# Summing results by accumulating transfers from GpSimd in place of VectorE additions

**Trace summary.** How to read it: one execution, slowest core, us unless ns; L and a number is a source line. 1 busy time by engine, 2 the same in 40 slices (tenths; PEclk the granted TensorE clock), 3 DMA queues, 4 the chain that set the end, 5 groups by cost and what they waited for, 6 DMA issues and landing times.

```text
span 1600.2 us, 15402 instructions
## 1 busy us (share of the span) xinstructions
PE 1471.0 (92%) x4560; PEld 839.7 (52%) x4560; DVE 1428.4 (89%) x1097; ACT 485.8 (30%) x513; POOL 1013.5 (63%) x642
## 2 busy tenths in 40 slices
PE   0168999999999999999999999999999999999999
PEld 0024555565555555565555655555555655556555
DVE  0247999989999899999999899998999999998996
ACT  0012333333332333233332323333332332333232
POOL 7778888888888778685868868686786830000000
PEclk9989999999999999999999999999999999999999
DMA  3676778967777767776787676767777666775520
GB/s 96 128 160 158 187 174 200 232 138 175 168 170 167 187 169 163 170 166 152 175 188 190 145 169 164 174 162 180 173 166 178 150 162 159 184 191 143 118 59 0
DMA packets 112621, 255.68 MB, mean 160 GB/s; under 512 B 23667, under 2 KB 54108, under 8 KB 112566
## 3 DMA queue, kind: packets, MB, share of 16 engines
q1 hardware_dynamic: 92132, 249.68, 63.6%
q0 software_dynamic: 20416, 5.43, 3.8%
q10 hardware_dynamic: 18, 0.01, 0.0%
HBM read 236.40 MB, written 18.62 MB: 159 GB/s over the span
## 4 chain that ended last, share of the span: by engine, by line
PE 67%; DVE 18%; issue 8%; POOL 2%; DMA 2%; SPq 1%; ACT 0%; DVEq 0%; POOLq 0%; ACTq 0%
PE acc L762 39%; DVE prod L548 9%; PE acc L772 9%; PE acc L768 8%; PE acc L769 8%; DVE low L568 6%; POOL emb L370 2%; PE ps_m L796 2%; DMA shift_x<-x_dram 1%; DVE cur L614 1%; PE ps_m L788 1%; PE ps_m L786 1%; SPq L247 1%; DVE cur L619 1%; PE ps_m L803 0%
## 5 line engine op out<-in xcount | busy, mean ns | idle before, releaser
L370 POOL DMA_INDIRECT emb<-in_tbl,ids_now x624 | 1005.0, 1611 | 282.4 <-issue 187.2
L762 PE MATMUL acc<-prod,w_sb 128*128 128x512 f32 (+1 forms) x2056 | 941.7, 596 | 33.9 <-DVE prod L558 18.9
L548 DVE TENSOR_TENSOR prod<-tile_x,tile_h 128x1280 f32<-128x1280 f32 x512 | 739.0, 1490 | 59.9 <-PE acc L772 32.8
L485 ACT ACTIVATE high<-prod 128x1024 fp32r<-128x1024 f32 (+1 forms) x318 | 363.7, 1144 | 934.7 <-PE acc L772 673.6
L762 PEld LDWEIGHTS acc<-prod,w_sb 128*128 128x128 f32 (+1 forms) x2056 | 389.1, 190 | 406.4 <-issue 365.7
L568 DVE TENSOR_TENSOR low<-prod,high 128x1024 fp32r<-128x1024 f32 (+1 forms) x318 | 423.4, 1332 | 1.5 <-ACT high L485 1.5
L768 PE MATMUL acc<-high,w_high 128*128 128x512 f32 (+1 forms) x700 | 403.7, 577 | 0.0
L542 DVE TENSOR_TENSOR prod<-shift_x 117x1536 f32<-117x1536 f32 x127 | 256.8, 2023 | 30.6 <-PE acc L772 27.4
L769 PE MATMUL acc<-high,w_low 128*128 128x512 f32 (+1 forms) x700 | 275.7, 394 | 0.0
L772 PE MATMUL acc<-low,w_high 128*128 128x512 f32 (+1 forms) x700 | 221.7, 405 | 39.0 <-DVE low L568 38.3
L768 PEld LDWEIGHTS acc<-high,w_high 128*128 128x128 f32 (+1 forms) x700 | 132.1, 189 | 93.0 <-issue 71.5
(11 more groups left out here) (50 smaller groups left out, 208.0 us busy)
## 6 DMA issues: line engine op xcount, KB each, us to landing
tile_x<-x_dram SPq DMA_DIRECT2D x160, 512.0 KB, 9.3
shift_x<-x_dram SPq DMA_DIRECT2D x480, 156.0 KB
tile_h<-h_dram SPq DMA_DIRECT2D x128, 512.0 KB, 7.6
emb<-in_tbl,ids_now POOLq DMA_INDIRECT x624, 2.4
h_dram<-next_h SPq DMA_DIRECT2D x32, 256.0 KB, 4.9
x_dram<-emb_t SPq DMA_DIRECT2D x30, 256.0 KB, 2.5
x_dram<-emb_t SPq DMA_DIRECT2D x32, 56.0 KB, 2.1
w_sb<-in_w SPq DMA_DIRECT2D x1, 704.0 KB, 7.8
```

What stands on the lines that cost most here:

```text
L370: nc.gpsimd.indirect_dma_start(out=emb[:, p, f * DIM:(f + 1) * DIM], out_offset=None, in_=tables[f], in_offset=bass.IndirectOffsetOnAxis(a ...
L485: nc.scalar.activation(high[0:rows, part, 0:slab.split, :], prod[0:rows, slot, tiles, :], ACT.Copy).then_inc(high_made, 1)
L548: last = nc.vector.tensor_tensor(prod[:, slot, :, piece:piece + PIECE], tiles[:, :, cols], h[:, u:u + 1, cols].broadcast_to([PART, XT, PIE ...
L762: last = nc.tensor.matmul(acc, w, prod[0:rows, slot, c, :], start=slab.first and c == 0, stop=slab.last and not slab.split and c == many - 1)
```

**Old kernel.**

- median of 3 runs: 1601.79 us (1601.15 to 1603.61)
- the profiled execution: time, span: 1602.04 us, 1600.2 us
- busy, share of the span: TensorE 92%, VectorE 89%, ScalarE 30%, GpSimd 63%
- VectorE, 250 to 1460 us: the eight sums of 13 blocks (lines 614, 586, 619, 591, 624, 599, 631, 607): 15.9 + 9.0 + 9.0 + 5.5 + 5.5 + 3.8 + 3.8 + 3.7 = 56.2 us
- GpSimd, 250 to 1460 us: gathers: 476, mean 1.70 us; idle 0.30 us between two
- GpSimd, 0 to 150 us (VectorE busy 52.95 us): 110 instructions, 115.91 us, mean 1.05 us
- median time from issue to landing: `h_dram` store of 256 KB 4.9 us, `x_dram` store of 56 KB 2.1 us, `tile_x` load of 512 KB 9.3 us

**Reference program.**

```python
e = jnp.stack([tbl_0[ids[:, 0]], ..., tbl_38[ids[:, 38]]], axis=1)      # 2048 x 39 x 16
z0 = jnp.einsum('bid,bjd->bdij', x0, x0).reshape(B, D, F0 * F0)
cur0 = jax.nn.relu(jnp.einsum('bdk,kl->bld', z0, W0))                   # 128 channels
next_h, direct0 = jnp.split(cur0, 2, axis=1)
z1 = jnp.einsum('bid,bjd->bdij', x0, next_h).reshape(B, D, F0 * Fk)
cur1 = jax.nn.relu(jnp.einsum('bdk,kl->bld', z1, W1))
z = jnp.sum(jnp.concatenate([direct0, cur1], axis=1), axis=-1)          # 2048 x 192
h = jnp.concatenate([z, dense_ctx], axis=1)
h = jnp.maximum(h @ W_top1 + b_top1, 0.0)
h = jnp.maximum(h @ W_top2 + b_top2, 0.0)
y = h @ W_top3
```

**Patch.** VectorE's additions go. ScalarE writes the odd half of layer 1 to a tile of its own, `cur1_odd`. The sums over halves and dimensions are ten transfers of a block that add to their destination in SBUF (eight that add, two that copy to `feat_a` and `feat_b`), five in a chain for `cur1` and five for `direct`. GpSimd issues them between the gathers, after the fields listed in `CUR1_AT` and `DIRECT_AT`; each waits for the one before it in its chain. The relus that write `direct` and `cur1` anew now wait for the last transfer of the chain. The perceptron's parts come four, four and two steps later.

```diff
+STAGES = 5
+CUR1_AT, DIRECT_AT = [24, 26, 28, 30, 32], [24, 26, 28, 36, 38]
...
+            def add_direct(b, stage):
+                at = b % 2 * PART
+                to = feat_b[0:HALF, at:at + PART]
+                if stage == 0:
+                    pool.wait_ge(cur0_ready, 2 * b + 2)
+                    pool.dma_start(direct[0:HALF, :], direct[HALF:, :], accum_op=ALU.add).then_inc(direct_sums, 16)
+                    return
+                pool.wait_ge(direct_sums, SUM_SEM * b + 16 * stage)
+                if stage == 1:
+                    pool.dma_start(direct[0:HALF, 0:512], direct[0:HALF, 512:1024],
+                                   accum_op=ALU.add).then_inc(direct_sums, 16)
+                elif stage == 2:
+                    pool.dma_start(direct[0:HALF, 0:256], direct[0:HALF, 256:512],
+                                   accum_op=ALU.add).then_inc(direct_sums, 16)
+                elif stage == 3:
+                    if b >= 2:
+                        pool.wait_ge(m1_done, b // 2)
+                    pool.dma_start(to, direct[0:HALF, 0:128]).then_inc(direct_sums, 16)
+                else:
+                    pool.dma_start(to, direct[0:HALF, 128:256], accum_op=ALU.add).then_inc(direct_sums, 16)
+
+            def add_cur1(b, stage):
+                at = b % 2 * PART
+                to = feat_a[:, at:at + PART]
+                if stage == 0:
+                    pool.wait_ge(cur1_both, b + 1)
+                    pool.dma_start(cur1[:, :], cur1_odd[:, :], accum_op=ALU.add).then_inc(cur1_sums, 16)
+                    return
+                pool.wait_ge(cur1_sums, SUM_SEM * b + 16 * stage)
...
+            def sums(b, f):
+                if b >= 1 and f in CUR1_AT:
+                    add_cur1(b - 1, CUR1_AT.index(f))
+                if f in DIRECT_AT:
+                    add_direct(b, DIRECT_AT.index(f))
+
+            def gather_and_sum(p, b, rows_in):
+                for f in rest:
+                    gather(p, [f], lambda f: rows_in)
+                    sums(b, f)
...
-                gather(1, rest, lambda f: gathered[1])
+                gather_and_sum(1, 2 * g - 2, gathered[1])
...
-                    gather(0, rest, lambda f: gathered[0])
+                    gather_and_sum(0, 2 * g - 1, gathered[0])
+            for b in range(BLOCKS - 3, BLOCKS):
+                for f in rest:
+                    sums(b, f)
...
                 act.wait_ge(used, end)
                 if not first:
-                    act.wait_ge(direct_summed, b)
+                    act.wait_ge(direct_sums, SUM_SEM * b)
                     act.wait_ge(h_stored[p], 16 * b)
...
-            def move_dsum(b):
-                act.wait_ge(direct_summed, b + 1)
-                nc.scalar.activation(dsum_odd, dsum[HALF:, :], ACT.Copy).then_inc(dsum_odd_ready, 1)
-
             def relu1(b):
                 act.wait_ge(used, slab_at(b, steps_of(b).l1_even_end))
                 if not fixed(b, 0):
-                    act.wait_ge(feat_a_ready, b)
+                    act.wait_ge(cur1_sums, SUM_SEM * b)
                 nc.scalar.activation(cur1[:, :], acc1[:, :], ACT.Relu).then_inc(cur1_even, 1)
+
+            def relu1_odd(b, end):
+                act.wait_ge(used, end)
+                nc.scalar.activation(cur1_odd[:, :], acc1[:, :], ACT.Relu).then_inc(cur1_both, 1)
...
+                    if i == 0 and not first:
+                        relu1_odd(b - 1, slab_at(b, -N0))
...
-            def add_odd(b, end):
-                dve.wait_ge(used, end)
-                dve.wait_ge(cur1_even, b + 1)
-                nc.vector.scalar_tensor_tensor(cur1[:, :], acc1[:, :], 0.0, cur1[:, :],
-                                               ALU.max, ALU.add).then_inc(cur1_both, 1)
...
             def mlp1(turn, cols, blocks):
-                pe.wait_ge(feat_b_ready, blocks)
+                pe.wait_ge(direct_sums, SUM_SEM * blocks)
                 pe.wait_ge(context_in, 16 * (turn + 1))
-                pe.wait_ge(feat_a_ready, blocks)
+                pe.wait_ge(cur1_sums, SUM_SEM * blocks)
...
-                        if i == 3:
+                        if i == 7:
                             mlp1(turn, cols, blocks)
-                        if i == 6:
+                        if i == 10:
                             mlp2(turn, cols)
-                        if i == 12:
+                        if i == 14:
                             mlp3(turn, cols)
```

More of the change, by code:

```diff
@@ L67 @@
 SLOTS, HIGHS, LAG = 4, 2, 2
-Steps = namedtuple("Steps", "relu0_odd evacuate_1 halve_direct move_dsum join_direct relu1 relu0_even transpose evacuate "
+Steps = namedtuple("Steps", "relu0_odd evacuate_1 relu1 relu0_even transpose evacuate "
                    "own_shift_1 l1_even_end next_0 next_0_end next_1")
-STEPS = Steps(relu0_odd=1, evacuate_1=None, halve_direct=5, move_dsum=8, join_direct=10, relu1=9, relu0_even=13,
+STEPS = Steps(relu0_odd=1, evacuate_1=None, relu1=9, relu0_even=13,
               transpose=16, evacuate=18, own_shift_1=None, l1_even_end=8, next_0=8, next_0_end=12, next_1=20)
-FIRST_STEPS = Steps(relu0_odd=9, evacuate_1=10, halve_direct=13, move_dsum=17, join_direct=20, relu1=12, relu0_even=21,
+FIRST_STEPS = Steps(relu0_odd=9, evacuate_1=10, relu1=12, relu0_even=21,
                     transpose=25, evacuate=27, own_shift_1=4, l1_even_end=12, next_0=16, next_0_end=20, next_1=24)
+STAGES = 5
+CUR1_AT, DIRECT_AT = [24, 26, 28, 30, 32], [24, 26, 28, 36, 38]
 def splits(slabs):
@@ L130, in cin_kernel @@
         cur1 = sb("cur1", [PART, COLS])
-        dsum = sb("dsum", [PART, PART])
+        cur1_odd = sb("cur1_odd", [PART, COLS])
         w0_sb = sb("w0_sb", [K0, len(PAIRS0), CH])
@@ L147, in cin_kernel @@
         hid2 = sb("hid2", [PART, M2, PAIR])
-        small = sb("small", [PART, PAIR])
-        dsum_odd = small[0:HALF, 0:PART]
-        y_now = small[HALF:HALF + 1, :]
+        y_now = sb("y_now", [1, PAIR])
         w0b_sb = prod[0:K0, 0].rearrange("p t c -> p (t c)")[:, 0:len(PAIRS0) * CH].rearrange(
@@ L196, in cin_kernel @@
         cur1_both = sem("cur1_both")
[L197 to L204, removed]
+        direct_sums = sem("direct_sums")
+        cur1_sums = sem("cur1_sums")
+        last_feat_a = sem("last_feat_a")
         context_in = sem("context_in")
@@ L219, in cin_kernel @@
         GATH_SEM = 16 * FIELDS
+        SUM_SEM = 16 * STAGES
         PAIRS = BLOCKS // 2
@@ new lines, in add_cur1 @@
+            def add_cur1(b, stage):
[6 more added lines that the diff above has]
+                pool.wait_ge(cur1_sums, SUM_SEM * b + 16 * stage)
+                if stage == 1:
+                    pool.dma_start(cur1[:, 0:512], cur1[:, 512:1024], accum_op=ALU.add).then_inc(cur1_sums, 16)
+                elif stage == 2:
+                    pool.dma_start(cur1[:, 0:256], cur1[:, 256:512], accum_op=ALU.add).then_inc(cur1_sums, 16)
+                elif stage == 3:
+                    if b >= 2:
+                        pool.wait_ge(m1_done, b // 2)
+                    pool.dma_start(to, cur1[:, 0:128]).then_inc(cur1_sums, 16)
+                else:
+                    pool.dma_start(to, cur1[:, 128:256], accum_op=ALU.add).then_inc(cur1_sums, 16)
@@ L497, in body @@
                         round_high(slabs, i, slab_at(b, 0), split_at(b))
+                    if i == 0 and not first:
+                        relu1_odd(b - 1, slab_at(b, -N0))
                     if i == steps.relu0_odd:
                         relu0(b, 1, slab_at(b, 8 if first else 0), first)
-                    if i == 6 and turn is not None:
-                        hidden1(turn, cols)
                     if i == steps.evacuate_1:
                         evacuate(1)
[L504 to L507, removed]
                     if i == steps.relu1:
                         relu1(b)
+                    if i == 10 and turn is not None:
+                        hidden1(turn, cols)
+                    if i == 12 and turn is not None:
+                        hidden2(turn, cols)
                     if i == steps.relu0_even and more_h:
                         relu0(b + 1, 0, slab_at(b, steps.next_0_end))
-                    if i == 14 and turn is not None:
+                    if i == min(16, len(slabs) - 1) and turn is not None:
                         score(turn, cols, at)
@@ L582, in subtract_behind @@
                     subtract(before, i - LAG, (i - LAG) % SLOTS, -at % HIGHS, k - at)
[L584 to L608, removed]
@@ L675, in add_last, with body @@
                     nc.vector.tensor_tensor(feat_a[:, PART:], cur[:, 0:128], cur[:, 128:256],
-                                            ALU.add).then_inc(feat_a_ready, 1)
-            def body(b, pair, more_h=True, odd=False):
+                                            ALU.add).then_inc(last_feat_a, 1)
+            def body(b, more_h=True):
                 slabs, steps = slabs_of(b), steps_of(b)
                 first = fixed(b, 0)
```

(14 more changed lines are left out.)

**Effect.** Slower: a run takes 19.8% more time than it did.

The changed kernel took 1920.93 us, median of 4 runs (1911.02 to 1923.86), 319 us more than before; the ratio is 1.198 (95% interval 1.193 to 1.202). The profiled execution had a span of 1920.2 us.

The account below looks back on a forecast made before the run. The prediction took the loop through GpSimd's gathers and adds as the bound: 92 us to the relu plus 17 us to the next transpose, 109 us instead of 93, +208 us over 13 blocks less 8; 1800 us, range 1650 to 1930.

Parts of the forecast that it names:

- VectorE's relief: Eight sums leave VectorE, 4.3 us a block; TensorE's idle time caps the gain at 23 us in the steady stretch.
- goes round a loop: Transpose, gathers with adds on GpSimd, ScalarE's relu, next transpose: 109 us a block instead of 93.
- which relu is late: ScalarE's relu of the next block, 74 us after the copy before, now waits for direct's last add, after gather 38.
- From the copy of the transpose to the last landing of `direct`: GpSimd's part of the loop: 83 us gathers, 9 us issues, 8 us waits and landing, less 8 us: 92 us.
- 8 us less: GpSimd's gathers get shorter because VectorE is idler, an estimated 8 us off the 83 us.
- the waits between stages: GpSimd's waits between stages of the adds, together with the last landing, estimated at 8 us a block.
- From the relu to the next transpose: ScalarE's relu to TensorE's next transpose: perhaps 17 us with products already made, 21.3 us before.
- How many blocks: Each of 13 blocks loses 16 us in the loop, +208 us in all.
- 8 us were forecast to come back: The last blocks, which have no gathers, give back about 8 us.

**Why the time fell in the predicted range, and where a step of the prediction was wrong.**

- **The forecast** was 1800 us (1650 to 1930) in place of 1601.79; measured were 1920.93 us, 9 us below the end of the range, and a loss of 319 us where 198 had been forecast. It said that VectorE's relief can give back 23 us of the steady stretch at most, and that the block now goes round a loop: TensorE's transpose frees a buffer, GpSimd gathers 39 fields with the adds between them, ScalarE's next relu waits for the sums, and TensorE gets to the next transpose only behind that relu. Such a loop is what the trace shows: the copies of the transpose lie 115.9 us apart in place of 92.8. But it goes through another relu than the forecast's, so that the time still fell in the range is in part luck.
- **The main cause, measured:** before it may write `cur1` anew, ScalarE waits for the last of five chained transfers that sum it, 345.1 us in 12 blocks, 28.8 us a block. The kernel before ran that relu 58 to 63 us after the transpose was copied, and the changed kernel could run it after 52; but the first of the five transfers is now issued 47 to 61 us after the copy, because 25 gathers stand ahead of it, and the last one 73 to 80 us after it. With the sums of `cur1` alone left to transfers the kernel took 1867.4 us, 266 of the 319 us that were lost.
- **The step that failed: which relu is late.** The prediction let the relu of the next block wait for the sums of `direct`, whose last add comes after the last gather, and left the chain of `cur1`, which ends earlier, out of its sum. It had the moment of that relu in its rows (63 us after the copy) and did not set the chain against it. That chain is later against its own deadline: measured are 345.1 us of waits for `cur1` and 21.0 us for `direct` in the same stretch. With the transfers of `direct` alone the kernel took 1774.88 us, 102.7 us a block, so the step named is real (forecast, with five issues more: 109 us), but it is hidden behind the other one as long as both are there.
- **The terms of its sum.** From the copy of the transpose to the last landing of `direct` 92 us were forecast; in the blocks where the relu did wait for it, it started 90 to 94 us after the copy (1036.4 against 944.1 in one). Two terms behind this missed by nearly as much in opposite directions, which is luck: in that block the 39 gathers took 54.9 us, 16 us less than the 70.7 us in the kernel before, where 8 us less were forecast, and the waits between stages (14.8 us) and the last landing (2.3 us) took 17 us, where 8 were forecast. From the relu to the next transpose 17 us were forecast: measured are 17 to 21 us from the relu of the next block, but 28 to 43 us from the relu of `cur1`, which comes earlier in the block. So the loop through `cur1` is some 80 us to the relu and 36 us from there to the next transpose, 116 us a block, where 92 and 17 us had been forecast for the other: 7 us a block too short, because the relu that is late comes earlier and has more of the block behind it.
- **How many blocks.** The forecast took 16 us from each of 13 blocks. Measured, eleven blocks lost some 23 us each, and the first two gaps between copies, which were short before (69 and 73 us), lost 43 and 35 us. At the end, 8 us were forecast to come back, and 3 did between the last two copies.
- **What VectorE's relief was worth** can be read there: once the gathers are over, the last two copies of a transpose lie 87.1 us apart (1636.92 to 1724.02 us), before 90.3 us. That is 3.2 us in one block for 4.3 us of work taken from VectorE.
- **The transfers' bytes** are a small part: with the first three adds of each chain cut to 64 and 32 KB the kernel still took 1887.71 us, 33 us less. Nor does GpSimd's load alone explain the loss: with a second tile for `direct`, the tiles of `cur1` changing places and the perceptron eight steps later, and all ten transfers left, the kernel took 1762.91 us. GpSimd's own round of gathers, issues and waits for its own transfers took some 94 us there, about a block of the kernel before (93 us), so a relief of VectorE could hardly have shown.
- **Nor did an earlier place in the queue mend it:** with the chain of `cur1` moved up by 15 gathers the kernel took 2014.96 us, with both chains moved up 1860.02 us, which gives back 61 of the 319 us. In both, GpSimd, once it had waited for an add, was held at its next gather for up to 25 us, mostly until VectorE paused. What holds it was seen in the traces alone; no run took it away.
- **TensorE's clock** is a consequence and cost little. While TensorE waits the granted clock falls to its lower level, 1.2 GHz (0.50 of full speed from 885 to 890 us), and it was back at 1.00 from 910 us, after work had begun again at 901.7 us. The same number of matmuls was busy for 1499 us in place of 1471 us, which puts what the lower clock added to them at 28 us or less.

The last two copies of a transpose in the changed kernel (timeline of ScalarE: start, duration, instruction) show the 87.1 us:

```profile
1636.92 0.60 ACT L507 ACTIVATE emb_t<-ps_t 128x512 f32<-128x512 f32 x1
...
1724.02 0.60 ACT L507 ACTIVATE emb_t<-ps_t 128x512 f32<-128x512 f32 x1
```

and in the kernel before the 90.3 us:

```profile
1311.36 0.60 ACT L446 ACTIVATE emb_t<-ps_t 128x512 f32<-128x512 f32 x1
...
1401.69 0.60 ACT L446 ACTIVATE emb_t<-ps_t 128x512 f32<-128x512 f32 x1
```

**What to carry to other kernels.**

Work taken off a full engine and put into another engine's queue is done when that queue gets to it: set, for every tile that the work frees, the time at which its next writer wants it against the issue of the last step, counted from what lets the queue start, and do so for each chain and not only for the one that ends last. Here 4.3 us of additions a block became two chains, of which the one for `cur1` ended 76 to 83 us after the transpose and was wanted after 52. A queue that alternates between waiting for its own transfers and other work pays for each wait. Second buffers for the tiles, so that nobody soon waits for the end of a chain, were worth more (158 us) than an earlier place in the queue for both chains (61 us), but no form of the change that was run came near the 1601.79 us of the kernel that summed on VectorE.

**What the runs showed of the hardware.**

A gather that GpSimd begins after a wait can be held for long while VectorE works, mostly until VectorE pauses. In the kernel before, the first gather after a transpose took 12.03 or 14.6 us in eight blocks, off the critical path; in the run with `cur1` summed early single gathers took up to 25.03 us. All 72 gathers of over 5 us between 250 and 1720 us in seven traces (before, the change, and the runs with `cur1` early, with both chains early, with one chain alone and with second tiles) follow a wait, directly or behind one issue, and 60 of them end 0.8 to 1.0 us after VectorE begins a pause of over 0.1 us. A wait is not enough: 88 more gathers in these traces followed one and began while VectorE worked, and they took at most 3.1 us, most of them without a pause of VectorE. What makes the difference stays open. Gathers that follow each other without a wait pass between VectorE's instructions at 0.9 to 3 us each. The Trainium skill, "SBUF — State Buffer", section "Who interferes with whom", says that a VectorE instruction with two inputs in SBUF contends with a GpSimd instruction that reads SBUF, and that the ports which the two share are an exclusive lock. The traces agree in that GpSimd was held at gathers, which read their indices (`ids_now`) in SBUF, while VectorE ran such multiplications and subtractions; and the long gathers were held over many of them in a row.

An add of 512 KB within SBUF landed 11.4 us after its issue among tile loads (in the changed kernel, issued at 991.2 us; the DMA engines were busy throughout from 990 to 1003 us) and in about 5 us when the loads stood still; cut to 64 KB it still took 8.5 to 10.3 us among them, and 2.5 us when they stood still. The clock while TensorE waits, in stretches of 5 us of the changed kernel (window, length, busy time of PE, PEld, DVE, ACT and POOL, granted clock, DMA share, GB/s):

```profile
875.00:880.00 5.00, 5.00 (x17) 2.98 (x16) 5.00 (x4) 1.06 (x1) 4.63 (x2) 1.00 0.04 3
880.00:885.00 5.00, 0.70 (x4) 0.22 (x2) 2.89 (x3) 0.00 (x0) 4.39 (x5) 0.78 0.58 107
885.00:890.00 5.00, 0.00 (x0) 0.00 (x0) 0.00 (x0) 0.00 (x0) 3.43 (x4) 0.50 0.83 128
...
905.00:910.00 5.00, 5.00 (x16) 3.46 (x16) 0.00 (x0) 1.57 (x4) 1.49 (x3) 0.84 0.10 17
910.00:915.00 5.00, 5.00 (x15) 2.48 (x14) 4.04 (x4) 1.03 (x1) 2.15 (x3) 1.00 1.00 233
```

The clock was full up to 880 us, TensorE ran out of work at 880.7 us, the clock was at 0.50 (1.2 GHz) while TensorE idled, and full (2.4 GHz) again in the stretch from 910 us, after TensorE had worked on from 901.7 us.
